# Left factors of two product units through PSUM, and gather indices laid out ahead of the launch

### What does this kernel compute?

```python
embeds = emb_table[jnp.arange(F)[None, :], sx]              # 512 x 26 x 64
i1, i2 = np.triu_indices(F, k=1)                            # 325 pairs
bi = embeds[:, i1, :] * embeds[:, i2, :]
a = jax.nn.relu(jnp.einsum('bpd,da->bpa', bi, att_w_W) + att_w_b)
scores = jnp.einsum('bpa,ao->bpo', a, att_d_W) + att_d_b
w = jax.nn.softmax(scores, axis=1)
att_out = jnp.sum(w * bi, axis=1)
x = jnp.concatenate([att_out, dx], axis=-1)
...  # batch norm over the 512 rows, three ReLU layers (256, 128, 64), a sigmoid
```

### What was edited?

Three things. Units 17 and 23 (`LEFT`) are transposed back as before, and then ACT also copies the staged rows into the PSUM bank `tr_ps`, from which `products` reads its left factor; only units 29 and 31 still read SBUF alone. `kernel()` lays the sparse values out by gather on the host, and the dense features with features along the partitions, so that both come by one plain load. The row numbers are now made in the layout in which the gathers use them, for the first unit ahead of the rest, and the transposes by TensorE of the row numbers and of the dense features are gone. The idle products ahead of unit 0 grow from 20 to 28, and a few steps move to other places of their pair.

```diff
+LEFT, DIRECT = EXTRA_AT[2:4], EXTRA_AT[4:]
+COLUMNS = LEFT + DIRECT
+TURNED = tuple(v for v in range(NU) if v not in COLUMNS)
...
-        WARM_GATHER, WARM_PROD, WARM_SOFTMAX, WARM_NORM = 20, 14, 12, 18
+        WARM_GATHER, WARM_PROD, WARM_SOFTMAX, WARM_NORM = 28, 14, 12, 18
...
-        TURN_AT = {1: (0, "A"), 2: (0, "P"), ... 21: (9, "P"), 22: (10, "S"), 23: (10, "E")}
+        TURN_AT = {1: (0, "T"), 2: (0, "U"), ... 17: (7, "P"), 21: (9, "P"), 22: (10, "S")}
...
-        STAGE_AT = {5: (1, "U"), 11: (4, "S"), 17: (6, "U"), 23: (10, "A"), 29: (12, "B"), 31: (14, "B")}
+        STAGE_AT = {5: (1, "P"), 11: (3, "E"), 17: (6, "U"), 23: (9, "U"), 29: (12, "B"), 31: (14, "P")}
...
-            for h in range(H):
-                g = slice(h * NS * KM, (h + 1) * NS * KM)
-                sp.dma_start(sx_main[g, :, :], main_sx(h)).then_inc(main_loaded, 16)
+            sp.dma_start(sx_in[:, :, :].rearrange("p h g -> p (h g)"), sx_rows).then_inc(sx_loaded, 16)
...
+            sp.dma_start(feat[D:FEA, :], dx_t).then_inc(dx_loaded, 16)
...
+                        rows = rows_first if m == 0 else rows_all
                         nc.gpsimd.indirect_dma_start(
                             emb[:, 2 * v + kk, h, :], None, table.rearrange("f v d -> (f v) d"),
-                            bass.IndirectOffsetOnAxis(ap=rows_all[:, g:g + 1], axis=0),
+                            bass.IndirectOffsetOnAxis(ap=rows[:, h, g:g + 1], axis=0),
...
-            nc.tensor.matmul(tr_ps[1][:, 0:NG], first_rows[:, :, :].rearrange("p c j -> p (c j)"),
-                             ident[0:NG, 0:NG], start=True, stop=False)
-            pe.wait_ge(main_step, 3)
-            pe.wait_ge(spare_step, 3)
-            nc.tensor.matmul(tr_ps[1][:, 0:NG], sx_clip[:, :, :].rearrange("p c j -> p (c j)"),
-                             ident[0:NG, 0:NG], start=False, stop=True).then_inc(rows_turned, 1)
             keep_warm(WARM_GATHER, z_ps[:, 0, :])
-            pe.wait_ge(rows_ready, 2)
             turn(0)
...
-                if p == DX_PAIR:
-                    turn_dx()
...
+            def left_factor(v):
+
+                act.wait_ge(rows_back, EXTRA_AT.index(v) + 1)
+                nc.scalar.copy(tr_ps[v % 2][:, 0:X * Q],
+                               extra_stage[:, :, :, :].rearrange("p k c j -> p (k c j)")).then_inc(left_ready, 1)
...
+            def row_numbers(sx_g, wrap_g, clip_g, pos_g, first_g, rows_g, n):
+                nc.vector.tensor_scalar(wrap_g, sx_g, 0.0, float(V), ALU.is_lt, ALU.mult).then_inc(value_made, 1)
+                nc.vector.tensor_scalar(clip_g, sx_g, float(-V), float(V - 1), ALU.max, ALU.min).then_inc(value_made, 1)
+                dve.wait_ge(value_made, 2 * n)
+                nc.vector.tensor_tensor(pos_g, wrap_g, clip_g, ALU.add).then_inc(pos_made, 1)
+                dve.wait_ge(pos_made, n)
+                nc.vector.tensor_tensor(rows_g, pos_g, first_g, ALU.add).then_inc(rows_ready, 1)
...
+            row_numbers(sx_in[:, :, two], sx_wrap[:, :, two], sx_clip[:, :, two], sx_pos[:, :, two],
+                        bass.AP(first.tensor, first.offset, [part0, [0, H], [1, 2]]), rows_first[:, :, :], 1)
...
             def products(v):
-                if v in DIRECT:
-                    dve.wait_ge(direct_ready, (DIRECT.index(v) + 1) * 2)
+                if v in COLUMNS:
+                    dve.wait_ge(columns_ready, (COLUMNS.index(v) + 1) * 2)
+                    if v in LEFT:
+                        dve.wait_ge(left_ready, LEFT.index(v) + 1)
...
+    sx = np.asarray(inputs["r_sx"]).reshape(H, BH, F)
+    main = sx[:, :MAIN_COLS].reshape(H, NS * KM, C, F).transpose(2, 3, 0, 1)
+    spare = sx[:, MAIN_COLS:].reshape(H, C, NS * KM, SPARE).transpose(1, 3, 0, 2)
+    laid_out = {"r_sx": np.concatenate([main, spare], axis=1).reshape(C * Q, NG), "r_dx": np.asarray(inputs["r_dx"]).T}
```

More of the change, by code:

```diff
@@ L1 @@
+import math
 import concourse.bass as bass
@@ L39 @@
 NG = NS * H * KM
+PERIOD = F // math.gcd(F, SPARE)
 EXTRA_AT = (5, 11, 17, 23, 29, 31)
 MAIN_AT = tuple(v for v in range(NU) if v not in EXTRA_AT)
-DIRECT = EXTRA_AT[2:]
-TURNED = tuple(v for v in range(NU) if v not in DIRECT)
+LEFT, DIRECT = EXTRA_AT[2:4], EXTRA_AT[4:]
+COLUMNS = LEFT + DIRECT
+TURNED = tuple(v for v in range(NU) if v not in COLUMNS)
 NEEDS = tuple(s * UM + ((x + 1) * 2 * F - 1) // (2 * SPARE) for s in range(NS) for x in range(UE))
@@ L66, in column, with afm_kernel @@
     return X * MAIN_AT.index(v)
-def afm_kernel(nc, dx, sx, table, att_w, att_wb, att_d, att_db, gamma, beta,
+def afm_kernel(nc, dx_t, sx_rows, table, att_w, att_wb, att_d, att_db, gamma, beta,
                w1, b1, w2, b2, w3, b3, wf, bf, out):
@@ L96, in afm_kernel @@
         eps_sb = sb("eps_sb", [FEA, 1])
[L97 to L106, removed]
-        zero = sb("zero", [128, 1])
[L108 to L115, removed]
+        part = sb("part", [128, 1], I32)
+        quad = sb("quad", [128, 1])
+        place = sb("place", [128, 1])
+        run = sb("run", [128, 1])
+        gather_no = sb("gather_no", [128, PERIOD], I32)
+        field = sb("field", [128, PERIOD])
+        field_quot = sb("field_quot", [128, PERIOD], I32)
+        field_rem = sb("field_rem", [128, PERIOD])
+        field_wrap = sb("field_wrap", [128, PERIOD])
+        first_rows = sb("first_rows", [128, PERIOD])
+        zero = sb("zero", [128, 1])
+        sx_in = sb("sx_in", [128, H, NS * KM], I32)
+        sx_wrap = sb("sx_wrap", [128, H, NS * KM])
+        sx_clip = sb("sx_clip", [128, H, NS * KM])
+        sx_pos = sb("sx_pos", [128, H, NS * KM])
+        rows_first = sb("rows_first", [128, H, 2], I32)
+        rows_all = sb("rows_all", [128, H, NS * KM], I32)
         emb = sb("emb", [128, 2 * NU, H, D])
@@ L148, in afm_kernel @@
         l2_ps, l3_ps = (g_ps, tr_ps[0]), (tr_ps[1], s_ps)
-        main_loaded = sem("main_loaded")
-        spare_loaded = sem("spare_loaded")
+        sx_loaded = sem("sx_loaded")
         iota_made = sem("iota_made")
-        run_step = sem("run_step")
+        field_step = sem("field_step")
         bases_made = sem("bases_made")
@@ L160, in afm_kernel @@
         dense_loaded = sem("dense_loaded")
-        main_step = sem("main_step")
-        spare_step = sem("spare_step")
-        rows_turned = sem("rows_turned")
+        value_made = sem("value_made")
+        place_made = sem("place_made")
+        pos_made = sem("pos_made")
         rows_ready = sem("rows_ready")
@@ L169, in afm_kernel @@
         rows_back = sem("rows_back")
-        direct_ready = sem("direct_ready")
+        columns_ready = sem("columns_ready")
+        left_ready = sem("left_ready")
         turned = sem("turned")
@@ L186, in afm_kernel @@
         pooled_done = sem("pooled_done")
-        dx_turned = sem("dx_turned")
-        dx_ready = sem("dx_ready")
+        dx_loaded = sem("dx_loaded")
         feat_ready = sem("feat_ready")
@@ L203, in afm_kernel @@
         stored = sem("stored")
-        WARM_GATHER, WARM_PROD, WARM_SOFTMAX, WARM_NORM = 20, 14, 12, 18
-        N_ATT, N_DENSE = 16 * 7, 16 * 12
-        TURN_AT = {1: (0, "A"), 2: (0, "P"), 3: (1, "A"), 4: (1, "U"), 5: (1, "C"), 6: (2, "T"), 7: (2, "C"), 9: (3, "C"),
-                   11: (4, "E"), 12: (4, "E"), 13: (5, "P"), 15: (6, "B"), 21: (9, "P"), 22: (10, "S"), 23: (10, "E")}
+        WARM_GATHER, WARM_PROD, WARM_SOFTMAX, WARM_NORM = 28, 14, 12, 18
+        N_ATT, N_DENSE = 16 * 7, 16 * 11
+        TURN_AT = {1: (0, "T"), 2: (0, "U"), 3: (1, "A"), 4: (1, "U"), 5: (1, "C"), 6: (2, "T"), 7: (2, "C"), 9: (3, "C"),
+                   11: (4, "E"), 12: (4, "E"), 13: (5, "P"), 15: (6, "B"), 17: (7, "P"), 21: (9, "P"), 22: (10, "S")}
         for v in range(8, NU):
@@ L218, in afm_kernel @@
         UNTURN_AT = {5: (1, "B"), 11: (4, "P"), 17: (7, "T"), 23: (10, "S"), 29: (13, "T"), 31: (15, "S")}
-        STAGE_AT = {5: (1, "U"), 11: (4, "S"), 17: (6, "U"), 23: (10, "A"), 29: (12, "B"), 31: (14, "B")}
+        STAGE_AT = {5: (1, "P"), 11: (3, "E"), 17: (6, "U"), 23: (9, "U"), 29: (12, "B"), 31: (14, "P")}
         LATE_EXP = (3, 9, 14)
-        DX_PAIR = 2
+        EARLY_PAIRS = 2
         POOL_AT = {(6, "P"): [0], (7, "P"): [1], (8, "P"): [2], (9, "P"): [3], (10, "P"): [4], (11, "P"): [5],
@@ L243, in diag_piece @@
             copy(att_diag[quad, b % 2, 0:m, c, :], att_compact[quad, 0:m, :]).then_inc(ready, 16)
[L245 to L252, removed]
         feat_h = feat[:, :].rearrange("p (h n) -> p h n", h=H)
@@ L293, in _ @@
             sp.dma_start(beta_sb[:, :], beta.rearrange("(p n) -> p n", n=1)).then_inc(dense_loaded, 16)
-            sp.wait_ge(zeros_made, 2)
-            sp.dma_start(dx_rows[:, :, D:FEA], dx.rearrange("(t p) n -> p t n", p=128)).then_inc(dense_loaded, 16)
+            sp.dma_start(feat[D:FEA, :], dx_t).then_inc(dx_loaded, 16)
             for b in range(LAST - 1):
@@ L315, in _ @@
         def _(pool):
```

(109 more changed lines are left out.)

### What does the profiler show before the change?

The page is one execution under the profiler, slowest core; times in us unless marked ns, Lnnn a source line. Parts: engine busy times, 40 slices in busy tenths (PEclk is TensorE's granted clock), DMA queues, the critical chain, the costliest instruction groups (busy, mean ns, idle before and its releaser), DMA issues.

```text
span 184.2 us, 4497 instructions
## 1 busy us (share of the span) xinstructions
PE 170.9 (93%) x1860; PEld 76.9 (42%) x1860; DVE 139.7 (76%) x177; ACT 126.5 (69%) x226; POOL 103.2 (56%) x113
## 2 busy tenths in 40 slices
PE   2978599999999999999979999999799999999985
PEld 1974122333233333434333434342435343539961
DVE  4315666767979796789986799977898989959651
ACT  6911576968789777887766897767776688664144
POOL 2677777777787777787877777877771000000000
PEclk9999879999999999999999999999999999999999
DMA  1220110110110510111410111401102200000000
GB/s 19 67 35 21 32 29 21 34 29 21 33 29 23 86 31 24 30 29 30 73 32 21 29 32 36 65 26 29 32 22 41 33 0 4 2 4 0 4 4 0
DMA packets 16542, 5.10 MB, mean 28 GB/s; under 512 B 14523, under 2 KB 14858, under 8 KB 16522
## 3 DMA queue, kind: packets, MB, share of 16 engines
q0 software_dynamic: 3328, 3.41, 7.5%
q1 hardware_dynamic: 12752, 1.39, 5.6%
q10 hardware_dynamic: 442, 0.01, 0.1%
HBM read 3.77 MB, written 0.00 MB: 20 GB/s over the span
## 4 chain that ended last, share of the span: by engine, by line
POOL 50%; PE 26%; issue 16%; DVE 3%; DMA 2%; POOLq 1%; ACT 1%; SPq 0%; DVEq 0%
POOL emb L332 50%; PE z_ps L374 10%; PE s_ps L388 5%; PE g_ps L414 3%; PE tr_ps L442 2%; DMA emb<-in_L_rec_emb_table,rows_all 1%; PE z_ps L498 1%; PE tr_ps L414 1%; DMA sx_main<-in_r_sx 1%; PE z_ps L430 1%; POOLq L71 1%; PE z_ps L512 1%; DVE pooled_i L773 1%; DVE pooled L779 1%; PE tr_ps L351 1%
## 5 line engine op out<-in xcount | busy, mean ns | idle before, releaser
L332 POOL DMA_INDIRECT emb<-in_L_rec_emb_table,rows_all x104 | 102.1, 982 | 35.0 <-issue 31.4
L561 ACT ACTIVATE hid<-z_ps,att_bias 128x872 f32<-128x872 f32 (+1 forms) x96 | 90.7, 988 | 24.3 <-PE z_ps L374 24.3
L706 DVE TENSOR_TENSOR prod<-tr_ps,emb_t 128x2496 f32<-128x2496 f32 x28 | 77.1, 2754 | 24.4 <-ACT extra_t L529 14.5
L374 PE MATMUL z_ps<-prod,att_w 64*64 64x436 f32 (+1 forms) x768 | 84.2, 547 | 3.2 <-DVE prod L708 2.0
L388 PE MATMUL s_ps<-hid,att_d_slide 128*32 128x325 f32 x512 | 41.6, 443 | 0.1
L374 PEld LDWEIGHTS z_ps<-prod,att_w 64*64 64x64 f32 x768 | 23.8, 133 | 39.9 <-issue 21.9
L388 PEld LDWEIGHTS s_ps<-hid,att_d_slide 128*32 128x32 f32 x512 | 13.5, 109 | 28.4 <-issue 18.3
L521 ACT COPY emb_t<-tr_ps 128x208 f32<-128x208 f32 x28 | 9.3, 334 | 18.2 <-PE tr_ps L351 18.0
L351 PE MATMUL tr_ps<-ident,emb 128*128 128x128 f32 x56 | 12.3, 302 | 3.6 <-DMA emb<-in_L_rec_emb_table,rows_all 3.6
L351 PEld LDWEIGHTS tr_ps<-ident,emb 128*128 128x128 f32 x56 | 5.9, 143 | 17.4 <-issue 9.2
L414 PEld LDWEIGHTS g_ps<-att_diag,emb 128*64 128x64 f32 x192 | 8.8, 137 | 6.5 <-issue 5.8
(11 more groups left out here) (96 smaller groups left out, 88.1 us busy)
## 6 DMA issues: line engine op xcount, KB each, us to landing
emb<-in_L_rec_emb_table,rows_all POOLq DMA_INDIRECT x104, 2.4
att_diag<-att_compact SPq DMA_DIRECT2D x16, 63.4 KB
w_sb<-in_L_rec_w SPq DMA_DIRECT2D x1, 128.0 KB
w_sb<-in_L_rec_w SPq DMA_DIRECT2D x1, 77.0 KB
b_sb<-in_L_rec_b SPq DMA_DIRECT2D x3, 0.5 KB
sx_main<-in_r_sx SPq DMA_DIRECT2D x2, 21.1 KB
sx_spare<-in_r_sx ACTq DMA_DIRECT2D x2, 4.9 KB
att_w<-in_L_rec_att_w_W SPq DMA_DIRECT2D x2, 16.0 KB
```

Source lines behind the costliest of these rows:

```text
L332: nc.gpsimd.indirect_dma_start(emb[:, 2 * v + kk, h, :], None, table.rearrange("f v d -> (f v) d"), bass.IndirectOffsetOnAxis(ap=rows_all[ ...
L374: mm = nc.tensor.matmul(z_ps[kk * A:(kk + 1) * A, 2 * (n % 2) + h, 0:width], att_w2[rows, :], cols[rows, kk, lo:lo + width], start=True, s ...
L561: nc.scalar.activation(hid[:, u % HID_RING, :, lo:lo + width], z_ps[:, 2 * (n % 2):2 * (n % 2) + 2, 0:width], ACT.Relu, bias=att_bias[:, : ...
L706: nc.vector.tensor_tensor(slot[:, :, 0:NFULL].rearrange("p x (s i) -> p x s i", i=F), left, right, ALU.mult).then_inc(prod_ready, 1)
```

### How fast was the old version?

| what | before |
|---|---|
| median of 3 runs | 187.53 us (186.42 to 187.8) |
| the profiled execution's own time | 186.07 us |
| its span | 184.2 us |
| TensorE matmul, busy | 170.9 us (93%) |
| VectorE, busy | 139.7 us (76%) |
| ACT, busy | 126.5 us (69%) |
| GpSimd, busy | 103.2 us (56%) |
| mean granted TensorE clock | 0.991 |
| chain that ended last, gathers on GpSimd | 50% of the span |
| the same chain, issue | 16% |
| the same chain, TensorE | 26% |

### What did the forecast say?

GpSimd's gathers were taken to bound the kernel through the first 130 us, with TensorE a close second. The terms 1.8 - 0.3 + 1.0 + 1.4 = 3.9 us led from 187.5 to 183.6 us, range 182.2 to 185.6.

### What happened to the run time?

Run time went down by 2.6%.

| | before | after |
|---|---|---|
| median | 186.97 us (4 runs, 186.31 to 187.8) | 182.45 us (4 runs, 181.97 to 182.81) |
| ratio to before, 95% interval | | 0.9737 [0.9698, 0.9776] |
| profiled execution: time, span | 186.07, 184.2 us | 182.13, 180.3 us |

The change made the kernel 4.5 us faster by the medians (186.97 - 182.45) and 3.9 us by the spans of the two profiled executions (184.2 - 180.3). Both spans have a mean granted clock of 0.991. The profiled execution of before took 186.07 us, less than any of its four runs in the table, so the spans put the gain lower than the medians do.

A forecast was written before the change was run, and what follows sets the result against it.

The forecast's parts named there:

- The mechanism: Units 17 and 23: reading the left factor from PSUM should remove both gather delays, 3.4 us of the gather queue.
- the waits that TensorE gets back: Middle of the kernel: TensorE regains 1.02 us at 93.3 and about 1.4 us idle between 120 and 135.
- the start: First gather at 3.7 us, unit 0's transposes at 10.2 instead of 11.99: 1.8 us saved, idle products may cost 0.3.
- TensorE gets back only what it waited: Rule for the middle: of the 3.4 us freed in the gather queue, TensorE gains only its waits, 1.0 + 1.4 us.
- The counted costs: Two ACT copies of about 0.4 us and longer waits before products 17 and 23, cancelled by four dense-feature transposes leaving TensorE.
- The feared other side: Units 17 and 23: the new step order stalls TensorE about 3 us each, giving about 189.6 us; slower had chance 0.03.

### Why was the prediction right in its mechanism and off in two of its terms?

The forecast was 3.9 us, from 187.5 to 183.6; measured were 4.5, from 186.97 to 182.45. The mechanism held, and 182.45 lies just inside the range (182.2 to 185.6). What failed is the size of two terms of the sum: the waits that TensorE gets back, put at 1.0 + 1.4 = 2.4 us, came to 3.07, and the start, put at 1.8 - 0.3 = 1.5 us, came to 0.83 in the profiled execution (0.91 by the medians, with the new layout, when the left factors were there already). They erred in opposite directions, so that the 3.9 us of the forecast and the 3.9 us between the two spans agree partly by luck. Of the 1.15 us by which the time was missed, 0.56 is the starting point: 187.53 was the median of the three runs known then, 186.97 that of four.

**The main cause of the gain is that two VectorE products no longer hold up GpSimd's gathers.** Before, the products of units 17 and 23 read both factors from SBUF, and the gather that started under each took 2.40 and 2.93 us instead of 0.94. With the left factor read from PSUM and, apart from an earlier place for collecting unit 23, nothing else of the change, no gather took over 1.10 us and the kernel fell from 186.61 to 183.36 us, by 3.25. With everything else of the change but both factors in SBUF, it took 185.72 us, 0.89 less than before. There two gathers took 2.59 and 3.55 us. The two parts make 4.14 us; the kernel after, at 182.45, lies 4.16 below the same 186.61.

The Trainium skill, page "SBUF — State Buffer", section "Who interferes with whom", says that a VectorE instruction with two SBUF inputs contends with a GpSimd instruction that reads SBUF. The four held gathers of these traces agree: 2.40, 2.93, 2.59 and 3.55 us, each under a product with both inputs in SBUF. The same section infers that a `tensor_tensor` leaves GpSimd's descriptor writing alone; these indirect gathers were held by one all the same, for 1.5 to 2.6 us beyond their 0.94, and the measurement decides.

**"TensorE gets back only what it waited" was the right rule with too small a number.** I added printed idle, 1.02 us at one transpose and about 1.4 between 120 and 135 us. The starts of the transposes give more. Units are transposed in pairs, and at three pairs of before the second unit's transposes came 1.45, 0.85 and 1.43 us after the first's, where 0.22 suffices, so 3.07 us were lost. Printed idle begins only at the modelled end of the matmul before. Between the scores of units 15 and 16, 21 and 22, 23 and 24 the kernel after won 1.25, 0.64 and 1.18 us, 3.07 together.

**The start, put at 1.8 us less 0.3, did not carry through.** Its first steps were right: the first gather at 3.76 us (forecast 3.7), and the gathers of unit 0 in time for a transpose at about 10.2 (it stood at 10.24 in the run without left factors). The 28 idle products delayed it to 10.63 in the kernel after. But TensorE's lead over before, by the starts of the score products, was 0.80 us at unit 0, 0.83 at unit 2 and 1.05 at unit 15. The runs show two things that the sum left out.

- The clock. In the profiled execution after, as in that of before, the granted clock was 0.88 on the mean between 16 and 30 us. The run without left factors has the same order of work at the start, had the clock at 1.00 there, and led before by 1.79 us at unit 2 and 1.78 at unit 15. From the start of unit 1's hidden layer to the scores of unit 0 it took 2.95 us, the kernel after 3.73. The kernel before lost the same 0.78 us (4.55 against 3.77 with the left factors alone, at the full clock), but by unit 2 that had made no difference, since TensorE then waited for gathers. In the kernel after, the lead stayed at 0.8 to 1.06 us up to unit 15, with no later wait that would have hidden the loss. What it cost at the end is not shown, since no execution of this kernel had the full clock; with unit 1's transposes put back, the one run of four at the full clock had a span of 179.4 us, the others 179.7 to 180.2.
- The place of unit 1. Its transposes were moved behind two thirds of unit 0's hidden layer, so that its product started at 18.40 us, as before (18.39). With them put back alone, the product started at 16.84 us and TensorE led by 0.6 us more up to unit 21. Whether this pays at the end is open: the kernel took 181.52 us against 182.45, but its profiled execution ended only 0.1 us earlier, after a wait for a late gather.

How much of the start reaches the end is known only roughly: without the left factors it was 0.89 us by the medians (start and layout together), on top of them 0.91 (183.36 to 182.45). The profiled executions alone would give 0.3 and 0.9 us, but that of before, at 186.07 us, was about the fastest of its kind (186.06 to 188.09). A held gather ended 0.64 to 0.82 us after the two-part product that held it, so gathers that arrive earlier under it are only held longer, 3.55 us instead of 2.93.

**The counted costs cancelled nearly as assumed.** The left copies took about 0.4 us on ACT and were done before VectorE was free, so neither product waited for them. Between units 17 and 18 the kernel after lost 0.25 us of its lead. So did the run without left factors, so this is not the price of the copies: in both, ACT collects unit 23 between ReLU rounds of units 18 and 19 (at 101.8 and 102.6 us), and in before later, at 107.9. The dense transposes took 0.66 us of TensorE before; without them unit 5's hidden layer waits 0.37 us for ACT in their stead, and the lead is 0.84 us at unit 4 and at unit 6, so they bring nothing. Against the 0.25 us lost stand 0.22 at units 8 and 9, where four transposes took 0.87 us in before and 0.66 after.

**The feared other side did not come.** The order collect, transpose, copy back, copy left, multiply was to stall TensorE by 3 us at each unit; the product of unit 17 began right behind that of unit 16 (at 87.37 us, the last part of unit 16 at 87.20), and that of unit 23 right behind unit 22's (at 113.60 and 113.43).

### What carries over to other kernels?

A gather queue that is issued by GpSimd should be read together with what VectorE does: look for single gathers that take two or three times the median, and see whether a VectorE instruction with both inputs in SBUF covers them. Moving one input to PSUM, with a copy on an engine that has time, cost nothing on the path here; collecting one unit earlier for it cost 0.25 us. When two chains run side by side at nearly the same rate, price a saved wait by the distance between starts rather than by printed idle, and follow an early start beyond the first unit before it is counted: it is worth only what the next unit and the slower chain let through. Once TensorE sets the end, a stretch at its lower clock can cost time that a wait for gathers had hidden before: here 0.78 us at the first unit.

### What did the runs show of the hardware that was not expected?

- A gather that had started 0.09 us before a product with both inputs in SBUF ran through in 0.94 us (86.49 against 86.58). One that started 0.02 us after such a product was held under it and took 3.55 us. In the four cases the gather ended 0.64, 0.65, 0.82 and 0.64 us after the end of the product's second part, and 0.82, 0.83, 1.00 and 0.81 after that of its first; which of the two let it go is not shown. The Trainium skill, page "SBUF — State Buffer", section "A bandwidth-pool intuition that's wrong (but worth ruling out)", gives a transfer issued by GpSimd under a VectorE `tensor_copy` as blocked until about 115 ns after VectorE's end; these gathers ended later than that after either part.
- The granted clock between 16 and 30 us was 0.88 of 2.4 GHz on the mean, so partly at the lower level of 1.2 GHz, in the profiled executions of before, after and the one with unit 1 turned early. It was 1.00 in the other two, the one without left factors and the one with them alone. The order of work in these first units was the same in before and in the kernel with the left factors alone: at the start of the scores of unit 0 the two stood 0.76 us apart (25.92 and 25.16), at those of unit 2 they were level (35.62 and 35.69), since the faster one had then waited 1.18 us for a gather. Idle alone does not tell the two cases apart: TensorE had waited 2.18 us for unit 2's gathers in after, and 2.47 us, at the full clock, without the left factors.
- In the run with unit 1 turned early one gather landed 5.02 us after its issue by the chain, against a median of 2.4, while the attention weights were being moved by SyncE's queue. Whether these transfers delayed it was not tried.
